# One transfer for all weights, a new order of the poolings in a batch's first tiles, and a last tile without GpSimd, in a dynamic depthwise convolution

## The chip, the cores and the metric

The kernel runs on 1 core of a Trainium2 chip. The metric is the device time of one execution in microseconds (us). An execution is timed from outside; the profiler's span, from the first to the last instruction, is a little shorter.

## The reference

The layer makes its own 3x3 depthwise weights from the mean of its input, separately for each of 4 images, and then convolves with them. Only 4 of the 9 taps are used: the mask keeps the three above and the one to the left.

```python
B, DIM, H, W = 4, 192, 256, 256        # float32
pooled = x.mean(axis=(2, 3))
t = pooled @ w1.T                      # 192 -> 48
t = gamma * (t - running_mean) * rsqrt(running_var + 1e-5) + beta
t = relu(t)
wt = t @ w2.T + b2                     # 48 -> 192 * 9
wt = wt.reshape(b * DIM, 1, 3, 3) * MASK     # MASK: row 0 and the left tap of row 1
out = conv(x.reshape(1, b * DIM, 256, 256), wt, padding 1, groups = b * DIM)
out = out + bias
```

An image can be convolved only when all of it has been pooled. Input and output are 201 MB each.

## The kernel before

An image (the code says batch; they are counted from 0 here, so batch 3 is the last) is 3 groups of 64 channels. A channel's upper and lower half lie in two partitions, so a group fills 128. A tile is 8 image rows of a group, 128 x 2048 numbers, 1 MiB; a group has 16 tiles, a batch 48, the run 192 (`NT`).

Memory holds 24 tiles (`slots`), half a batch. So each image's tiles are read for the pooling, and 26 or 27 of each image's 48 tiles a second time for the convolution. While batch b is convolved, the tiles of batch b + 1 are loaded and pooled: `pass` loads (only pooled, m from 0 to 26, in a ring of 6 places), `keep` loads (pooled and kept, 21 tiles), and `again` loads (second reading). The function `steps` lists which loads SP issues in which tile's turn (`LOADS`); SP runs through that list in order and waits before each load for its place: loads 3 to 5 of the ring wait for the pooling of loads 0 to 2, loads 6 to 8 for the convolution of the batch's tiles 0 to 2, loads 9 and later for the pooling of the load six before (`wait_place`). The function `pools` lists in which tile's turn ScalarE pools a load (`POOLS`): a `pass` load two turns after its issue (`LAG`), the first loads of the batch after next (the last three turns of a batch issue them) in the first turn of the following batch, less those that VectorE pools (`by_dve`).

ScalarE's program for tile n (the loop at the end of its block) is: `start` of tile n + 1 (left tap and bias into the output buffer, after the store that used this buffer before), the poolings of this turn, in a batch's first tile the taps of groups 1 and 2 (`set_taps`), then the store of tile n, when VectorE has finished it. There are 3 output buffers. Engines run their programs in order; a DMA is issued by the queue of the engine in whose program it stands.

TensorE works on the upper 4 rows of a tile: three taps as products with diagonal matrices (`mats`, built by GpSimd from the taps). VectorE does three taps on the lower 4 rows (line 691) and adds TensorE's result to the upper ones (line 713). Between two batches (`net`) TensorE computes the hidden layer from the sums and then the taps: part 0 (group 0) at once, parts 1 and 2 (`net_taps`, 8 columns) behind the first tile's products. The second tile's products wait until ScalarE has copied these taps out of the PSUM memory they share.

The last batch has nothing to pool. Its tiles are divided in another way (from `FIRST_L` on): TensorE does two taps on the upper 4 rows, ScalarE and VectorE the same two on the lower 4 (lines 489 and 691), ScalarE the left tap into a buffer of its own, `z_buf` (line 498), VectorE the last row's `z_buf` (line 721) and the third tap on all rows (line 694), and GpSimd adds `z_buf` for the other 7 rows (line 409); then ScalarE stores the tile. Six output buffers are in use there.

At the very start SP issues 10 tiles of x, then the weights (w1, w2, b2, the four vectors of the normalisation twice, the bias: 14 transfers), the first halo row, and then the other tiles.

Of the kernel before, what the change touches and what calls it, by code (L numbers as in the profile page):

```python
# [12 lines left out]
HID = C // 4  # L13
# [15 lines left out]
RA = 4  # L29
# [32 lines left out]
KH = GPB * TAPS // 2  # L62
PARTS = ((0, TAPS), (TAPS, KH), (KH, GPB * TAPS))
# [55 lines left out]
BEFORE, LOADS = steps()  # L119
LAG = 2  # L120
# [56 lines left out]
def conv_kernel(nc, x, w1, gamma, beta, mean, var, w2, b2, bias, out):  # L177
# [4 lines left out]
    with ExitStack() as ctx:  # L182
# [10 lines left out]
        w1_sb = sb("w1_sb", [P, GPB, HID])  # L193

        w2_sb = sb("w2_sb", [HI + HID + 1, KH, P])
        bias_sb = sb("bias_sb", [P, GPB])
# [6 lines left out]
        bn = sb("bn", [HI + HID, 8])  # L203
# [39 lines left out]
        z_added = sem("z_added")  # L243

# [18 lines left out]
        def stores_of(k, n):  # L263

            return 16 * sum(out_place(m) == k for m in range(n))
# [22 lines left out]
        def _(sp):  # L288
# [56 lines left out]
            def load_halo(g):  # L345
# [4 lines left out]
                else:  # L350
                    sp.wait_ge(cleared, 2)
                sp.dma_start(halo[1:P:2, :], x_rows[g][0, P - 1]).then_inc(halo_in, 16)

            for k, what in enumerate(BEFORE):
                if pair_of(what) == what:
                    load(what)
                if k == 3 * LEAD - 1:
                    sp.dma_start(w1_sb[:, :, :], w1).then_inc(const_in, 16)
                    for j, lo in enumerate((0, HI)):
                        sp.dma_start(w2_sb[lo:lo + HID, :, :], w2[j]).then_inc(const_in, 16)  # L360
                        sp.dma_start(w2_sb[lo + HID:lo + HID + 1, :, :], b2[j]).then_inc(const_in, 16)
                    sp.wait_ge(cleared, 2)
# [13 lines left out]
        CONSTS = 16 * 14  # L376
# [3 lines left out]
        def _(gp):  # L380
            gp.memset(halo[:, :], 0.0).then_inc(cleared, 1)
            gp.memset(bn[:, :], 1.0).then_inc(cleared, 1)
            gp.memset(sums[:, :, :], 0.0).then_inc(cleared, 1)
            gp.memset(h_sb[:, :], 1.0).then_inc(ones_set, 1)
            def matrices(gg, count):
# [3 lines left out]
                for j, k in enumerate(PE_TAPS[:count]):  # L389
                    m = 3 * gg + j  # L390
                    if m >= MATS:
                        if j < 2:
                            gp.wait_ge(ps_full, (gg - 1) * TPG)
                        else:
                            gp.wait_ge(first_tap_done, gg * TPG)
# [5 lines left out]
            for gg in range(FIRST_L // TPG):  # L401
                matrices(gg, 3)

            matrices(FIRST_L // TPG, 2)
            for n in range(FIRST_L, NT):
# [4 lines left out]
                if n % TPG == 4 and n // TPG + 1 < B * GPB:  # L410
                    matrices(n // TPG + 1, 2)

        @block.scalar
        def _(act):
# [86 lines left out]
            act.wait_ge(cleared, 3)  # L501
# [13 lines left out]
            for n in range(NT):  # L515
                b, i = n // TPB, n % TPB
                last_of_batch = i == TPB - 1
                begin = start_last if n + 1 >= FIRST_L else start
# [6 lines left out]
                if i == 0:  # L525
# [6 lines left out]
                elif last_of_batch:  # L532
# [3 lines left out]
                    begin(n + 1)  # L536
                else:
                    store(n)
            for n in range(NT - 2, NT):
                store(n)  # L540

        @block.tensor
        def _(pe):
# [19 lines left out]
            def net(b):  # L563
# [15 lines left out]
                net_taps(b, 0)  # L579

# [8 lines left out]
            for n in range(NT):  # L589
# [18 lines left out]
                def taps_above(r, xr, ks):  # L608

                    nr = xr.shape[1] // W  # L610
                    for k in ks:
                        if t == 0 and r == 0:
# [3 lines left out]
                        elif k == 1:  # L616
                            last = mm(rows(ps, r, r + nr, 1, W), d[1], rows(xr, 0, nr, 0, W - 1), False,
                                      n >= FIRST_L)
# [4 lines left out]
                if n >= FIRST_L:  # L623
# [19 lines left out]
                if i == 0:  # L643
# [7 lines left out]
        def _(dve):  # L651
# [62 lines left out]
            for n in range(FIRST_L, NT):  # L714
# [18 lines left out]
                else:  # L733
                    lo = place(n // TPB, n % TPB) * FREE - W
                    add_tap2(rows(ob, 0, ROWS, 0, W - 1), rows(slots[:, lo:lo + FREE], 0, ROWS, 1, W),
                             rows(ps, 0, ROWS, 0, W - 1), n).then_inc(done, 1)

# [27 lines left out]
```

## Time and profile before

| | |
|---|---|
| runs | 1256.41, 1258.09, 1261.23 us; median 1258.09 |
| the profiled execution, its own time | 1261.1 us |
| its span | 1259.4 us |
| busy: TensorE, VectorE, ScalarE, GpSimd | 989.6, 919.9, 841.7, 206.4 us |
| moved by DMA | 514.47 MB, 409 GB/s over the span |
| the chain that ended last | DMA 59%, VectorE 17%, ScalarE 13%, issue 6%, TensorE 3% |

Busy time is an average over stages: a stage's limit is read from what the chain waits for in it and from the GB/s of that stretch. The chain names for each piece of time the work that the next step waited for. A row of the timeline is a start, a duration, the engine, the line, the operation, what is written and read with its size, and, in brackets, how long the engine was idle before and what ended that; instructions of one kind that follow each other are one row with a count. TensorE's clock (PEclk) is given as the share that was granted: 1.00 is 2.4 GHz, 0.50 is 1.2 GHz.

### The profile page before, as it was taken

How to read it: one execution, taken by the hardware profiler on the slowest of the kernel's cores; microseconds unless marked ns; L12 is line 12 of the kernel's file. 1: busy time of each engine (PE TensorE's matmuls, PEld its weight loads, DVE VectorE, ACT ScalarE, POOL GpSimd, SP SyncE). 2: the span in 40 equal slices, each digit the busy share in tenths (PEclk: the TensorE clock that was granted, in tenths of full speed). 3: DMA queues.
4: the chain of work that ended last, by engine and by line, in shares of the span. 5: the costliest groups of instructions: out<-in, count | busy, mean ns of one | idle time of the engine just before them, and what ended most of it. 6: DMA issues, size and time to landing. Idle time of an engine off the chain costs nothing.

```text
span 1259.4 us, 8114 instructions
## 1 busy us (share of the span) xinstructions
PE 989.6 (79%) x2562; PEld 451.8 (36%) x2562; DVE 919.9 (73%) x791; ACT 841.7 (67%) x845; POOL 206.4 (16%) x89
## 2 busy tenths in 40 slices
PE   0003999897788899899598799988959988888885
PEld 0003543342333544334243354433423334333331
DVE  0000888885778878889487878878947878999997
ACT  6788688732666758864376666984346667777774
POOL 0000000000000000000000000000000004999998
PEclk9999999999799989999899989999979999999998
DMA  8999999999999999999999999999999994999997
GB/s 349 426 421 418 395 410 427 427 426 426 427 426 428 393 358 426 427 428 426 425 427 427 427 399 391 427 427 427 426 426 427 426 418 170 383 426 427 427 426 318
DMA packets 71343, 514.47 MB, mean 409 GB/s; under 512 B 8610, under 2 KB 9506, under 8 KB 9604
## 3 DMA queue, kind: packets, MB, share of 16 engines
q1 hardware_dynamic: 43652, 312.61, 60.1%
q10 hardware_dynamic: 27648, 201.34, 37.9%
q8 instruction: 21, 0.34, 0.1%
q14 instruction: 22, 0.18, 0.0%
HBM read 312.59 MB, written 201.33 MB: 408 GB/s over the span
## 4 chain that ended last, share of the span: by engine, by line
DMA 59%; DVE 17%; ACT 13%; issue 6%; PE 3%; SPq 1%; POOLq 0%; DVEq 0%; ACTq 0%
DMA out_dram<-outs 35%; DMA slots<-x_dram 24%; ACT outs L477 7%; DVE tile_ps L691 5%; ACT slots L433 4%; DVE outs L691 3%; PE tile_ps L545 3%; DVE slots L694 3%; DVE outs L694 3%; DVE tile_ps L721 2%; DVE outs L713 1%; ACT outs L476 1%; SPq L342 1%; DVE slots L728 0%; POOLq L182 0%
## 5 line engine op out<-in xcount | busy, mean ns | idle before, releaser
L545 PE MATMUL tile_ps<-slots,mats 128*128 128x510 f32 (+3 forms) x2156 | 934.7, 588 | 130.9 <-DVE outs L713 104.9
L691 DVE SCALAR_TENSOR_TENSOR outs<-slots,taps,outs 128x1020 f32<-128x1020 f32 (+1 forms) x432 | 553.7, 1282 | 175.3 <-ACT outs L477 164.4
L545 PEld LDWEIGHTS tile_ps<-slots,mats 128*128 128x128 f32 x2156 | 405.2, 193 | 650.6 <-issue 644.3
L433 ACT ACTIVATE slots<-slots 128x2048 f32<-128x2048 f32 x184 | 349.5, 1900 | 99.7 <-DMA slots<-x_dram 99.3
L477 ACT ACTIVATE outs<-slots,bias_sb,taps 128x2040 f32<-128x2040 f32 x144 | 298.5, 2073 | 0.0
L476 ACT ACTIVATE outs<-bias_sb 128x8 f32<-128x8 f32 x144 | 30.6, 213 | 246.2 <-DMA out_dram<-outs 219.8
L713 DVE TENSOR_TENSOR outs<-outs,tile_ps 128x1024 f32<-128x1024 f32 x144 | 174.9, 1214 | 15.4 <-PE tile_ps L545 14.5
L397 POOL TENSOR_SCALAR_AFFINE_SELECT mats<-taps 128x128 f32<-128x128 f32 x33 | 13.8, 439 | 1032.6 <-PE tile_ps L545 556.1
L545 PE MATMUL tile_ps<-w_sb 128*48 128x144 f32 x164 | 26.0, 314 | 117.0 <-ACT tile_ps L430 114.4
L498 ACT ACTIVATE slots<-slots,bias_sb,taps 128x2040 f32<-128x2040 f32 x48 | 99.6, 2075 | 0.0
L409 POOL TENSOR_TENSOR outs<-outs,slots 128x1792 f32<-128x1792 f32 x24 | 96.1, 4006 | 11.7 <-DVE outs L694 11.4
L409 POOL TENSOR_TENSOR slots<-slots 128x1792 f32<-128x1792 f32 x24 | 96.0, 4000 | 3.6 <-DVE slots L694 3.6
L489 ACT ACTIVATE tile_ps<-slots,taps 128x1024 f32<-128x1024 f32 x48 | 53.7, 1118 | 44.9 <-DVE outs L694 23.7
L545 PEld LDWEIGHTS tile_ps<-w_sb 128*48 128x48 f32 x164 | 20.9, 135 | 120.9 <-issue 115.1
L691 DVE SCALAR_TENSOR_TENSOR tile_ps<-slots,taps,tile_ps 128x1020 f32<-128x1020 f32 x48 | 61.3, 1277 | 2.2 <-ACT tile_ps L489 2.2
L694 DVE SCALAR_TENSOR_TENSOR slots<-slots,taps,tile_ps 128x2040 f32<-128x2040 f32 (+2 forms) x26 | 55.9, 2156 | 0.0
L694 DVE SCALAR_TENSOR_TENSOR outs<-slots,taps,tile_ps 128x2040 f32<-128x2040 f32 (+1 forms) x24 | 55.4, 2307 | 0.0
L679 DVE TENSOR_REDUCE group_sums<-sums 128x3 f32<-128x51 f32 x4 | 0.8, 200 | 64.4 <-ACT slots L433 64.4
L433 ACT ACTIVATION_READ_ACCUMULATOR slots<-slots 128x1 f32 x184 | 34.3, 187 | 0.0
L654 DVE TENSOR_SCALAR bn<-bn 112x1 f32<-112x1 f32 x1 | 0.2, 154 | 32.9 <-DMA bias_sb<-bias_dram 32.9
L545 PE MATMUL tile_ps<-halo,mats 128*128 128x255 f32 (+1 forms) x66 | 19.4, 433 | 4.1 <-POOL mats L397 1.5
L721 DVE TENSOR_TENSOR tile_ps<-tile_ps,slots 128x256 f32<-128x256 f32 x48 | 20.7, 432 | 2.5 <-ACT slots L498 0.9
(40 smaller groups left out, 97.4 us busy)
## 6 DMA issues: line engine op xcount, KB each, us to landing
slots<-x_dram SPq DMA_DIRECT2D x283, 1024.0 KB, 18.5
out_dram<-outs ACTq DMA_DIRECT2D x168, 1024.0 KB, 9.2
out_dram<-slots ACTq DMA_DIRECT2D x24, 1024.0 KB, 10.7
slots<-x_dram SPq DMA_DIRECT2D x7, 2048.0 KB, 19.5
halo<-x_dram SPq DMA_DIRECT2D x12, 64.0 KB, 18.8
w_sb<-w_dram SPq DMA_DIRECT2D x2, 144.0 KB
w_sb<-w_dram SPq DMA_DIRECT2D x1, 72.0 KB
w_sb<-b_dram SPq DMA_DIRECT2D x2, 3.0 KB
```

The lines of the kernel that those rows point to most:

```text
L397: gp.affine_select(out=mats[:, m % MATS, :], in_=w.to_broadcast([P, P]), compare_op=ALU.is_equal, fill=0.0, base=0, pattern=[[-1, P]], cha ...
L409: gp.tensor_tensor(ob[:, 0:GR * W], ob[:, 0:GR * W], zb[:, 0:GR * W], ALU.add).then_inc(z_added, 1)
L433: act.activation(x_t, x_t, ACT.Copy, accum_out=to).then_inc(pooled, 1)
L476: act.activation(rows(o, 0, ROWS, 0, 1), bias_sb[:, g:g + 1].to_broadcast([P, ROWS]), ACT.Copy)
L477: act.activation(rows(o, 0, ROWS, 1, W), rows(xt(n), 0, ROWS, 0, W - 1), ACT.Identity, scale=tap(n, 3), bias=bias_sb[:, g:g + 1]).then_inc ...
L489: act.activation(tile_ps[n % 2][:, AF:], x_n[:, AF - W:FREE - W], ACT.Copy, scale=tap(n, 1))\
L498: act.activation(rows(z, 0, ROWS, 1, W), rows(x_n, 0, ROWS, 0, W - 1), ACT.Identity, scale=tap(n, 3), bias=bias_sb[:, g:g + 1]).then_inc(z ...
L545: return nc.tensor.matmul(out_ap, lhsT, rhs, start=start, stop=stop)
L691: return V.scalar_tensor_tensor(o, xr, tap(n, k), o, ALU.mult, ALU.add)
L694: return V.scalar_tensor_tensor(o, xr, tap(n, 2), ps, ALU.mult, ALU.add)
L713: V.tensor_tensor(ob[:, 0:AF], ob[:, 0:AF], ps[:, :], ALU.add).then_inc(done, 1)
L721: V.tensor_tensor(ps[:, GR * W:], ps[:, GR * W:], z_buf(n)[:, GR * W:], ALU.add).then_inc(low_added, 1)
```

## The change

Four edits.

1. All weights lie in one array, 128 x 923 numbers, and come by one transfer into one tile, `weights_sb`; w1, w2, bias and the normalisation's vectors are views of it. GpSimd's clearing of `bn` goes.
2. Poolings: a `pass` load that is issued in one of a batch's first 5 turns (`SOON`) is pooled one turn later instead of two. Of the loads 1 and 2 that are issued in the last turns of the batch before, load 1 stays in the first turn and load 2 is pooled in the second.
3. For the last batch TensorE makes all taps (parts 0, 1, 2) ahead of its first tile, and ScalarE copies parts 1 and 2 behind the start of that tile.
4. The last tile of all: TensorE does three taps on the upper 4 rows, with a third matrix that GpSimd builds some tiles earlier; VectorE three taps on the lower 4 rows, then adds `z_buf` and TensorE's part for the upper rows. GpSimd does not take part. ScalarE stores the lower half, then the upper half (512 KB each).

```diff
@@ poolings @@
-                at[n + LAG if n % TPB < BUSY else n // TPB * TPB + TPB].append(x)
+                if n % TPB < BUSY:
+                    at[n + (1 if n % TPB < SOON else LAG)].append(x)
+                else:
+                    at[n // TPB * TPB + TPB + m - 1].append(x)
@@ SP @@
                 if k == 3 * LEAD - 1:
-                    sp.dma_start(w1_sb[:, :, :], w1).then_inc(const_in, 16)
-                    for j, lo in enumerate((0, HI)):
-                        sp.dma_start(w2_sb[lo:lo + HID, :, :], w2[j]).then_inc(const_in, 16)
-                        sp.dma_start(w2_sb[lo + HID:lo + HID + 1, :, :], b2[j]).then_inc(const_in, 16)
-                    sp.wait_ge(cleared, 2)
-                    for lo in (0, HI):
-                        for i, v in enumerate((gamma, beta, mean, var)):
-                            sp.dma_start(bn[lo:lo + HID, i:i + 1], v.rearrange("(r a) -> r a", a=1))\
-                              .then_inc(const_in, 16)
-                    sp.dma_start(bias_sb[:, :], bias).then_inc(const_in, 16)
+                    sp.dma_start(weights_sb[:, :], weights).then_inc(const_in, 16)
                     load_halo(0)
@@ GpSimd @@
-            for n in range(FIRST_L, NT):
+            for n in range(FIRST_L, NT - 1):
                 ob, zb = out_buf(n), z_buf(n)
                 gp.wait_ge(z_made, n - FIRST_L + 1)
                 gp.wait_ge(done, n + 1)
                 gp.tensor_tensor(ob[:, 0:GR * W], ob[:, 0:GR * W], zb[:, 0:GR * W], ALU.add).then_inc(z_added, 1)
-                if n % TPG == 4 and n // TPG + 1 < B * GPB:
-                    matrices(n // TPG + 1, 2)
+                if n % TPG == 4:
+                    matrices(n // TPG + 1, range(2)) if n // TPG + 1 < B * GPB else matrices(n // TPG, (2,))
@@ ScalarE @@
+            def start_end(n):
...
+                act.wait_ge(z_added, n - FIRST_L - ZS + 1)
+                for o, lo, hi, made in ((ps, RA, ROWS, started), (z_buf(n), 0, RA, z_made)):
+                    act.activation(rows(o, lo, hi, 0, 1), bias_sb[:, g:g + 1].to_broadcast([P, hi - lo]), ACT.Copy)
+                    act.activation(rows(o, lo, hi, 1, W), rows(x_n, lo, hi, 0, W - 1), ACT.Identity, scale=tap(n, 3),
+                                   bias=bias_sb[:, g:g + 1]).then_inc(made, 1)
+
+            def store_end(n):
+                i = n % TPG
+                for lo, hi, last in ((AF, FREE, end_low), (0, AF, end_up)):
+                    act.wait_ge(last, 1)
+                    act.dma_start(out_g[n // TPG][:, i * FREE + lo:i * FREE + hi], out_buf(n)[:, lo:hi])\
+                       .then_inc(stored[out_place(n)], 16)
...
-                if i == 0:
+                if i == 0 and b < B - 1:
                     set_taps(b, 1)
                     set_taps(b, 2)
...
                     begin(n + 1)
+                    if n + 1 == FIRST_L:
+                        set_taps(b + 1, 1)
+                        set_taps(b + 1, 2)
...
-            for n in range(NT - 2, NT):
-                store(n)
+            store(NT - 2)
+            store_end(NT - 1)
@@ TensorE @@
                 net_taps(b, 0)
+                if b == B - 1:
+                    pe.wait_ge(done, b * TPB)
+                    net_taps(b, 1)
+                    net_taps(b, 2)
...
-                if i == 0:
+                if i == 0 and b < B - 1:
                     if b:
                         pe.wait_ge(done, n)
                     net_taps(b, 1)
@@ VectorE @@
-            for n in range(FIRST_L, NT):
+            for n in range(FIRST_L, NT - 1):
...
+            n = NT - 1
+            ob, ps, x_n = out_buf(n), tile_ps[n % 2], xt(n)
+            dve.wait_ge(started, n + 1)
+            add_tap(ps[:, AF:], x_n[:, AF - W:FREE - W], n, 1).then_inc(end_tap1, 1)
+            dve.wait_ge(end_tap1, 1)
+            add_tap(rows(ps, RA, ROWS, 1, W), rows(x_n, RA - 1, ROWS - 1, 0, W - 1), n, 0).then_inc(end_tap0, 1)
...
+            add_tap2(rows(ob, RA, ROWS, 0, W - 1), rows(x_n, RA - 1, ROWS - 1, 1, W), rows(ps, RA, ROWS, 0, W - 1), n)\
+                .then_inc(end_low, 1)
+            dve.wait_ge(z_made, n - FIRST_L + 1)
+            dve.wait_ge(ps_full, n + 1)
+            V.tensor_tensor(ob[:, 0:AF], z_buf(n)[:, 0:AF], ps[:, 0:AF], ALU.add).then_inc(end_up, 1)
```

Three places of the new order. Line numbers are those of each kernel, so the same call has another number in the changed one. First ScalarE at the start of batch 1 (and, alike, batch 2), before: the starts of tiles are the pairs at lines 476 and 477, a pooling is the operation at line 433, the copies of the taps stand at line 454.

```order
L433 ACTIVATE slots,sums<-slots 128x2048 x2
L454 ACTIVATE taps<-tile_ps 128x2
L454 ACTIVATE taps<-tile_ps 128x6
L442 DMA out_dram<-outs 128x2048
L476 ACTIVATE outs<-bias_sb 128x8
L477 ACTIVATE outs<-slots,bias_sb,taps 128x8x255
L442 DMA out_dram<-outs 128x2048
L476 ACTIVATE outs<-bias_sb 128x8
L477 ACTIVATE outs<-slots,bias_sb,taps 128x8x255
L433 ACTIVATE slots,sums<-slots 128x2048
L442 DMA out_dram<-outs 128x2048
L476 ACTIVATE outs<-bias_sb 128x8
```

And in the changed kernel, from the same point:

```order
L438 ACTIVATE slots,sums<-slots 128x2048
L459 ACTIVATE taps<-tile_ps 128x2
L459 ACTIVATE taps<-tile_ps 128x6
L447 DMA out_dram<-outs 128x2048
L481 ACTIVATE outs<-weights_sb 128x8
L482 ACTIVATE outs<-slots,weights_sb,taps 128x8x255
L438 ACTIVATE slots,sums<-slots 128x2048 x2
L447 DMA out_dram<-outs 128x2048
L481 ACTIVATE outs<-weights_sb 128x8
L482 ACTIVATE outs<-slots,weights_sb,taps 128x8x255
L438 ACTIVATE slots,sums<-slots 128x2048 x2
L447 DMA out_dram<-outs 128x2048
```

One of the two poolings ahead of the taps has moved behind the next tile's start, and each of the following tiles has the poolings that the next one had.

Second, TensorE around the first tile of the last batch, before: the tap columns are the products with `h_sb`, `halo` is the row above a group.

```order
L545 MATMUL tile_ps<-w_sb 48x144 x2
L545 MATMUL tile_ps<-h_sb,w_sb 128x1 x4
L545 MATMUL tile_ps<-w_sb 48x144 x2
L545 MATMUL tile_ps<-halo,mats 128x256
L545 MATMUL tile_ps<-halo,mats 128x255
L545 MATMUL tile_ps<-slots,mats 128x256
L545 MATMUL tile_ps<-slots,mats 128x255
L545 MATMUL tile_ps<-slots,mats 128x512
L545 MATMUL tile_ps<-slots,mats 128x2x255
L545 MATMUL tile_ps<-h_sb,w_sb 128x1 x8
L545 MATMUL tile_ps<-slots,mats 128x512
```

And in the changed kernel:

```order
L573 MATMUL tile_ps<-weights_sb 48x144 x2
L573 MATMUL tile_ps<-h_sb,weights_sb 128x1 x12
L573 MATMUL tile_ps<-weights_sb 48x144 x2
L573 MATMUL tile_ps<-halo,mats 128x256
L573 MATMUL tile_ps<-halo,mats 128x255
L573 MATMUL tile_ps<-slots,mats 128x256
L573 MATMUL tile_ps<-slots,mats 128x255
L573 MATMUL tile_ps<-slots,mats 128x512
L573 MATMUL tile_ps<-slots,mats 128x2x255
```

The 8 columns behind the first tile's products stand with the other 4 ahead of them.

Third, VectorE's last two tiles, before:

```order
L694 SCALAR_TENSOR_TENSOR slots<-slots,taps,tile_ps 128x8x255
L691 SCALAR_TENSOR_TENSOR tile_ps<-slots,taps,tile_ps 128x4x255
L721 TENSOR_TENSOR tile_ps<-tile_ps,slots 128x256
L728 COPY slots<-tile_ps 128x8
L694 SCALAR_TENSOR_TENSOR slots<-slots,taps,tile_ps 128x8x255
L691 SCALAR_TENSOR_TENSOR tile_ps<-slots,taps,tile_ps 128x4x255
L721 TENSOR_TENSOR tile_ps<-tile_ps,slots 128x256
L728 COPY slots<-tile_ps 128x8
L694 SCALAR_TENSOR_TENSOR slots<-slots,taps,tile_ps 128x8x255
```

And in the changed kernel:

```order
L723 SCALAR_TENSOR_TENSOR tile_ps<-slots,taps,tile_ps 128x4x255
L753 TENSOR_TENSOR tile_ps<-tile_ps,slots 128x256
L760 COPY slots<-tile_ps 128x8
L726 SCALAR_TENSOR_TENSOR slots<-slots,taps,tile_ps 128x8x255
L723 SCALAR_TENSOR_TENSOR tile_ps<-slots,taps,tile_ps 128x1024
L723 SCALAR_TENSOR_TENSOR tile_ps<-slots,taps,tile_ps 128x4x255
L777 COPY slots<-tile_ps 128x4
L726 SCALAR_TENSOR_TENSOR slots<-slots,taps,tile_ps 128x4x255
L782 TENSOR_TENSOR slots<-slots,tile_ps 128x1024
```

The last tile has two taps on the lower rows in PSUM, then the third tap on these rows alone, and an add of the upper half at the end.

## Rows read from the trace of the kernel before

**Rows 1.** Stretches: busy time by engine, PEclk, DMA share, GB/s in the last column.
```profile
24.00:32.00 8.00, 0.00 (x0) 0.00 (x0) 0.00 (x0) 6.75 (x8) 0.00 (x0) 1.00 0.70 246
128.00:156.00 28.00, 27.06 (x114) 15.07 (x113) 24.36 (x19) 18.88 (x24) 1.32 (x5) 1.00 0.99 392
156.00:176.00 20.00, 20.00 (x48) 8.83 (x47) 15.09 (x14) 15.80 (x17) 0.00 (x0) 1.00 1.01 400
180.00:420.00 240.00, 202.38 (x474) 88.66 (x473) 188.27 (x153) 147.70 (x148) 1.72 (x4) 0.96 1.01 425
426.00:440.00 14.00, 11.62 (x70) 8.51 (x69) 11.67 (x10) 12.35 (x14) 0.78 (x3) 0.88 0.99 383
440.00:458.00 18.00, 15.80 (x44) 7.44 (x43) 9.95 (x9) 7.68 (x11) 1.67 (x2) 0.81 0.93 351
458.00:476.00 18.00, 18.00 (x44) 8.00 (x43) 16.19 (x14) 12.43 (x14) 0.00 (x0) 1.00 0.99 383
738.00:748.00 10.00, 9.77 (x52) 6.69 (x52) 7.52 (x7) 7.25 (x11) 0.78 (x3) 0.83 1.01 409
748.00:760.00 12.00, 10.37 (x34) 5.28 (x34) 6.91 (x6) 4.51 (x8) 2.25 (x2) 0.86 0.98 370
760.00:782.00 22.00, 22.00 (x53) 9.82 (x52) 19.32 (x17) 16.25 (x16) 0.00 (x0) 1.00 1.01 389
1076.00:1236.00 160.00, 140.60 (x324) 58.23 (x323) 155.16 (x159) 124.00 (x117) 154.18 (x41) 1.00 1.01 426
444.00:448.00 4.00, 3.26 (x4) 1.51 (x5) 2.15 (x2) 2.66 (x6) 1.67 (x2) 0.50 0.98 338
```

**Rows 2.** Chain of waits in order of time: start, duration, what was waited for.
```profile
1077.39 1.46 DVE outs L694
1227.78 1.46 DVE outs L694
```

**Rows 3.** Timeline of SP's queue at the start: first weight transfer, next loads.
```profile
4.43 0.49 SPq L358 DMA_DIRECT2D w_sb<-w_dram  x1
20.53 49.18 SPq L342 DMA_DIRECT2D slots<-x_dram  x16
```

**Rows 4.** Timeline of TensorE and ScalarE, first tiles of batches 1 and 2.
```profile
441.03 1.51 PE L545 MATMUL tile_ps<-h_sb,w_sb 49*128 49x1 f32 x16
442.47 1.91 ACT L433 ACTIVATE slots<-slots 128x2048 f32<-128x2048 f32 x1 [2.30 <-DMA slots<-x_dram]
444.74 13.78 PE L545 MATMUL tile_ps<-slots,mats 128*128 128x512 f32 x25 [2.20 <-ACT taps L454]
750.95 9.58 PE L545 MATMUL tile_ps<-slots,mats 128*128 128x512 f32 x18 [1.63 <-ACT taps L454]
```

**Rows 5.** Timeline of ScalarE and SP: a tile's start, a pooling, load 12.
```profile
461.43 0.22 ACT L476 ACTIVATE outs<-bias_sb 128x8 f32<-128x8 f32 x1 [2.67 <-DMA out_dram<-outs]
469.39 1.89 ACT L433 ACTIVATE slots<-slots 128x2048 f32<-128x2048 f32 x1
471.40 0.33 SPq L342 DMA_DIRECT2D slots<-x_dram  x1
```

**Rows 6.** Timeline of TensorE and VectorE, first two tiles of the last batch.
```profile
1050.08 1.51 PE L545 MATMUL tile_ps<-h_sb,w_sb 49*128 49x1 f32 x16
1050.29 0.17 DVE L728 COPY outs<-tile_ps 128x8 f32<-128x8 f32 x1 [0.52 <-PE tile_ps L545]
1052.61 7.95 PE L545 MATMUL tile_ps<-slots,mats 128*128 128x512 f32 x18 [1.01 <-ACT taps L454]
1056.41 0.17 DVE L728 COPY outs<-tile_ps 128x8 f32<-128x8 f32 x1 [1.92 <-PE tile_ps L545]
```

**Rows 7.** Timeline of VectorE, GpSimd and ScalarE's queue at the end.
```profile
1246.60 1.28 DVE L691 SCALAR_TENSOR_TENSOR tile_ps<-slots,taps,tile_ps 128x1020 f32<-128x1020 f32 x1
1246.82 3.97 POOL L409 TENSOR_TENSOR slots<-slots 128x1792 f32<-128x1792 f32 x1 [0.16 <-DVE slots L694]
1254.97 0.34 ACTq L442 DMA_DIRECT2D out_dram<-slots  x1
```

More of the change, by code:

```diff
@@ L62 @@
 KH = GPB * TAPS // 2
+W1, W2 = GPB * HID, KH * P
+WEIGHTS = W1 + W2 + GPB + 8
 PARTS = ((0, TAPS), (TAPS, KH), (KH, GPB * TAPS))
@@ L119 @@
 BEFORE, LOADS = steps()
+SOON = 5
 LAG = 2
@@ L174, with conv_kernel @@
 LEADS = {x: k for k, x in enumerate(x for b in range(1, B) for x in [("pass", b, m) for m in range(LEAD)] if by_dve(x))}
-def conv_kernel(nc, x, w1, gamma, beta, mean, var, w2, b2, bias, out):
+def conv_kernel(nc, x, weights, out):
     x_g = x.rearrange("b (g c) (h r) w -> (b g) (c h) (r w)", c=CG, h=2)
@@ L243, in conv_kernel @@
         z_added = sem("z_added")
+        end_tap1 = sem("end_tap1")
+        end_tap0 = sem("end_tap0")
+        end_low = sem("end_low")
+        end_up = sem("end_up")
         def slot(s):
@@ L263, in stores_of @@
         def stores_of(k, n):
-            return 16 * sum(out_place(m) == k for m in range(n))
+            return sum(16 if m < NT - 1 else 32 for m in range(n) if out_place(m) == k)
         def z_buf(n):
@@ L381, in _, with matrices @@
             gp.memset(halo[:, :], 0.0).then_inc(cleared, 1)
-            gp.memset(bn[:, :], 1.0).then_inc(cleared, 1)
             gp.memset(sums[:, :, :], 0.0).then_inc(cleared, 1)
             gp.memset(h_sb[:, :], 1.0).then_inc(ones_set, 1)
-            def matrices(gg, count):
+            def matrices(gg, which):
                 b, g = gg // GPB, gg % GPB
                 gp.wait_ge(taps_set, TAPS_SET * b + (1 if g == 0 else TAPS_SET))
-                for j, k in enumerate(PE_TAPS[:count]):
-                    m = 3 * gg + j
+                for j in which:
+                    k, m = PE_TAPS[j], 3 * gg + j
                     if m >= MATS:
@@ L401, in _ @@
             for gg in range(FIRST_L // TPG):
-                matrices(gg, 3)
-            matrices(FIRST_L // TPG, 2)
-            for n in range(FIRST_L, NT):
+                matrices(gg, range(3))
+            matrices(FIRST_L // TPG, range(2))
+            for n in range(FIRST_L, NT - 1):
                 ob, zb = out_buf(n), z_buf(n)
@@ L499, in start_last @@
                                bias=bias_sb[:, g:g + 1]).then_inc(z_made, 1)
-            act.wait_ge(cleared, 3)
+            def start_end(n):
+                g = n % TPB // TPG
+                s, lands = conv_load(n)
+                act.wait_ge(landed[s], lands)
+                act.wait_ge(done, n - 1)
+                x_n, ps = xt(n), tile_ps[n % 2]
+                act.wait_ge(z_added, n - FIRST_L - ZS + 1)
[9 more added lines that the diff above has]
+                       .then_inc(stored[out_place(n)], 16)
+            act.wait_ge(cleared, 2)
             first = BEFORE[:TPB]
@@ L517, in _ @@
                 last_of_batch = i == TPB - 1
-                begin = start_last if n + 1 >= FIRST_L else start
+                begin = start_end if n + 1 == NT - 1 else start_last if n + 1 >= FIRST_L else start
                 if not last_of_batch:
@@ L611, in taps_above @@
                     for k in ks:
-                        if t == 0 and r == 0:
+                        if t == 0 and r == 0 or n == NT - 1:
                             pe.wait_ge(mats_built, 3 * gg - max(gg - FIRST_L // TPG, 0) + k + 1)
```

41 lines of the change are left out of this document (26 added, 15 removed).

## The prediction

> **What bounds the kernel now.** I read the stretches table first, since its last column (GB/s of all DMA) shows in which stage the transfers are the limit [rows 1]. Away from the starts of batches it stands at 425 GB/s (180 to 420 us), and at 426 in most of the last batch; I take 426 as what the queues can move. So until the last batch the kernel is worth its bytes, and a change gains only where that column sags: 246 GB/s at 24 to 32 us, and less than 426 in the first tiles of each batch.
>
> The last batch differs. The chain of waits, read next, has a VectorE link in every tile there, 36 tiles from 1077.39 to 1227.78, so 4.18 us each [rows 2], and VectorE is busy 155.16 of 160 us [rows 1]. The transfers run at 426 GB/s beside it, but they are not on the chain. This stage is worth 48 tiles of 4.18 us plus a tail, and only its two ends can give.
>
> Idle DMA time is length × (1 − GB/s ÷ 426). At the start: 8 × (1 − 246/426) = 3.4 us. First batch: 2.2 (128 to 156) and 1.2 (156 to 176). Second: 1.4, 3.2, 1.8 (426 to 440, 458, 476). Third: 0.4, 1.6, 1.9 (738 to 748, 760, 782). Together 13.7 us in three batches.
>
> **Start: the weights.** SP issues from 4.43 us the 14 small transfers and the first halo row, and comes to the next load of x only at 20.53 [rows 3]. The x loads issued ahead of them are some 10.5 MB, or 24.6 us at 426 GB/s, so the queue runs low at about 27 us; the sag follows. With one transfer the next loads are issued about 10 us before the queue could run dry, so the sag goes. What is added: 128 × 923 × 4 B = 473 KB instead of 378 KB, 0.1 MB or 0.2 us. Gain 3.4 − 0.2 = 3.2. Bounds: if its 3.7 KB rows move at half the rate it takes 2.2 us instead of 1.1, and the gain is 2.0; at best the whole 3.4. The bytes before the network's start are DMA-limited to the last load, so this gain stays.
>
> **Poolings.** Two things move, as the ScalarE rows of the change show. First, the pooling of load 2 of the next batch leaves the first tile of batches 1 and 2 (counted from 0). There it waits 2.30 us for its load and begins at 442.47, and ScalarE's copy of taps 1 and 2 stands behind it; TensorE had their values ready at about 442.5 (441.03 + 1.51) and waits 2.20 us for the copy, to 444.74 [rows 4]. Without it the taps can be set at about 442.7 and TensorE starts some 1.7 us earlier. In the third batch the same wait of TensorE is 1.63 [rows 4], of which about 1.2 goes. TensorE then ran at the lower clock, 1.2 of 2.4 GHz (0.50 granted at 444 to 448 [rows 1]), so that 25 matmuls took 13.78 us [rows 4], against 53 in 22 us at the granted clock of 1.00 [rows 1]: about 3 us more. The fall came after the idle time, so it may go too, but I count it only in the range. What is late next: the pooling now stands in the second tile, so the load that waits for its place (load 5) is issued about 2.6 us later. I therefore take 60% of the idle time of the middle stretches (3.2 + 1.6 = 4.8): 2.9 us.
>
> Second, loads 3 to 9 are pooled one tile earlier, in three batches. SP may issue load 12 only when load 6 is pooled: at 469.39 to 471.3 in ScalarE's order, and SP issues at 471.40 [rows 5]. In the new order it stands one tile start and one store ahead of that, so it should come one tile (5 to 6 us) earlier, and the loads behind it too. That fills the late stretches (1.2 + 1.8 + 1.9 = 4.9). I take three quarters: 3.7 us. The early stretches (2.2 + 1.4 + 0.4) wait for loads that nothing here moves: 0.
>
> Sum of the poolings: 6.6. Bounds: 1.5, if the later load 5 and waits of ScalarE for landings eat most; 9.7, all idle time but the early stretches.
>
> The price is that ScalarE stands in order: a pooling a tile earlier may wait for its load, and the tile's store and the next tile's start wait behind it. I cost it at nothing, because ScalarE waited for a store at these points anyway (2.67 us at 461.43 [rows 5]) and the loads are issued earlier too. If that cover is gone each such wait costs up to 2.30, as the one above.
>
> **All taps ahead of the last batch.** TensorE now does the 8 tap columns, 1.51 us at 1050.08 [rows 6], before the batch's first tile instead of behind it. So the first tile's matmuls end 1.5 us later, and VectorE's last step of it, which waits for them at 1050.29, starts at 1051.8. The second tile's matmuls start at once, not after 1.01 us of waiting for ScalarE [rows 6], so at 1051.6 instead of 1052.61. VectorE's last step of the second tile stood at 1056.41, after 1.92 of waiting for TensorE; now VectorE itself is the limit: 1051.8 plus one tile of 4.18 is 1056.0. Gain 0.4. Between −1.5 (TensorE's clock falls in the longer row of narrow matmuls) and +1.5.
>
> **Tail.** GpSimd's pass over the last tile goes. The tile before it keeps its pass, 1246.82 to 1250.79 [rows 7], and its store comes next. VectorE starts the last tile at 1246.60 as before; three multiply-adds at 1.28 [rows 7], a narrow copy and an add of 1024 columns (taken as 1.3) end at about 1251.9. The two half stores are thus issued behind that store, by 1252. Before, the last store was issued at 1254.97 and the span ended 4.4 us later [rows 7]: 2.46 for 1.05 MB at 426 GB/s, and 2.0 fixed. Now three stores with 2.1 MB follow 1250.8: 2.0 + 4.9 gives 1257.7, against 1259.4. Gain 1.7; the DMA queue, not VectorE, is late next. If the halves did not queue, 1252 + 2.0 + 1.23 = 1255.2 and the gain is 4.2, the upper bound; if the fixed 2.0 is paid once more, −0.3.
>
> The last batch's 426 GB/s were reached with whole stores of 1 MiB, and no row here shows halves; I count on the full rate, since the halves are queued behind another store. The Trainium skill (DMA: Bandwidth & Descriptors, section Bandwidth) speaks against the split: it tells to batch transfers to at least 1 MiB for 75% of peak. By 75% of the full rate, as an estimate from that page, the 2.1 MB would take 6.6 us instead of 4.9 and the tail would give nothing.
>
> **Sum.** 3.2 + 6.6 + 0.4 + 1.7 = 11.9 us against the profiled execution, 1259.4 in its span and 1261.1 by its own time: 1249.2. The median of the runs shown is 1258.09, so 1246.2 from there. The profiled one had stretches at half clock, part of whose cost I count as gained and which another run may not have had; I take 1247.
>
> **Rivals.**
> (a) The poolings give nothing: the idle time only moves, because load 5 is later and freed places, not poolings, hold SP. For it: the early stretches show such idle time. Against: load 12 was issued within 0.2 us of its pooling's end. Then 3.2 + 0.4 + 1.7 = 5.3: 1253.
> (b) The single transfer's rows and the half stores are slow: 2.0 and −0.3 in place of 3.2 and 1.7. For it: no row here shows 3.7 KB rows or half stores. Against: the sag at 24 to 32 us held many transfers of a few bytes, these are neither. Gain 8.7: 1249.4; with poolings at half their value 5.4, 1252.7; middle 1251. The page's rule named above would land here.
> (c) More than I count: TensorE's clock does not fall, all idle time but the early stretches goes (9.7), the last batch gains 1.5, the tail 2.5: 3.2 + 9.7 + 1.5 + 2.5 = 16.9, so 1241.
> (d) Slower: ScalarE, in order, waits for the landing of each load that is pooled early. In the old place one pooling waited 2.30 us [rows 4]; a tile (5 to 6 us) earlier, loads that are issued no sooner could hold it some 6 us. If loads 8 and 9 do so in three batches, 36 us are lost, less what five tiles per batch have to spare: 312 us from 426 to 738 for 48 tiles are 6.5 a tile, and 12 matmuls at 22 us for 53 take 5.0 [rows 1], so 1.5 × 5 × 3 = 22. The 14 us left against the other gains of 5.3 make 1267. From 9 us of such waits per batch (27 = 22 + 5.3) the change loses. Against: loads 6 to 8 wait for places that TensorE's second tile frees, and that starts sooner.
>
> **Chances.** Forecast 0.60, its own range 1243 to 1251; (a) 0.15; (b) 0.11; (c) 0.10; (d) 0.04. The range 1241 to 1253.5 leaves out (d), half of (c) and the worse part of (a). About 0.5%, 6.3 us, is what a measurement of this kernel can tell from no change: under 1251.8 is faster. The forecast lies there nearly whole (0.58), (c) 0.10, two thirds of (b) 0.07, a quarter of (a) 0.04: 0.79. Slower, above 1264.4, holds most of (d): 0.03. The rest is the same: 0.18.
>
> **What would show it.** Right: 24 to 32 us at about 420 GB/s; the pooling of the last load ends about 3 us earlier; TensorE's second tile of batches 1 and 2 starts within 0.6 us of the tap columns' end; 458 to 476 and 760 to 782, shifted, above 410 GB/s; the last batch still at 4.18 us a tile; no GpSimd pass after the last but one tile, and the end about 7 us after that pass. Wrong: ScalarE idle for a DMA into the slots in the first six tiles of a batch, GB/s as low as before there, or a last store that lands 4 us or more after the one ahead of it.

## The result, and the profile after

| | before | after |
|---|---|---|
| median of 16 runs each, us | 1260.89 (1256.41 to 1263.18) | 1255.97 (1252.72 to 1259.17) |
| ratio, 95% interval | | 0.9961 (0.9952 to 0.9971) |
| profiled execution, own time / span | 1261.1 / 1259.4 | 1255.37 / 1253.4 |

The change gains 4.9 us (3.7 to 6.1), 0.4%, not the 11.9 of the sum, and 1255.97 lies above the range, which ended at 1253.5. The forecast named 0.5% as what can be told from no change: by that bound the two kernels are the same.

The stretches of the changed kernel that answer to [rows 1], shifted with the batches (columns as there, GB/s last):

```profile
24.00:32.00 8.00, 0.00 (x0) 0.00 (x0) 0.15 (x1) 6.74 (x8) 0.00 (x0) 1.00 1.01 424
153.00:173.00 20.00, 20.00 (x48) 8.83 (x47) 16.65 (x14) 16.30 (x17) 0.00 (x0) 1.00 1.01 397
436.00:454.00 18.00, 17.64 (x51) 8.52 (x51) 15.68 (x14) 13.05 (x16) 2.43 (x2) 1.00 0.99 380
454.00:472.00 18.00, 18.00 (x43) 7.98 (x42) 13.57 (x12) 15.57 (x16) 0.00 (x0) 1.00 1.01 426
753.00:775.00 22.00, 22.00 (x53) 9.82 (x52) 18.74 (x16) 17.49 (x19) 0.00 (x0) 1.00 1.00 419
1069.00:1229.00 160.00, 140.49 (x323) 57.85 (x321) 155.27 (x157) 123.43 (x115) 154.55 (x44) 1.00 1.01 425
```

Nearly every sign that the forecast named is there: 424 for 246 at the start (SP issues the next load at 5.55 us, not at 20.53 as in [rows 3]), 426 and 419 for 383 and 389 in the late stretches, the second tile of batch 1 0.36 us behind its tap columns. Yet most of the gain isn't. So the profiles were cut at four marks: ScalarE's first hidden-layer step (the start), its fourth one (three batches later), the end of VectorE's last step on the last batch's second tile, and that on the last tile but one. From the third mark to the fourth, 45 tiles, all profiles below take 187.8 to 188.1 us, one 188.85. The kernels under the second row are those of the experiments. Times are in us; the clock is TensorE's granted clock from the second mark to the third:

| kernel | start | three batches | last batch's first two tiles | clock there | end | ratio (95%) |
|---|---|---|---|---|---|---|
| before | 129.76 | 914.55 | 14.51 | 1.00 | 12.69 | 1 |
| after | 126.66 | 910.04 | 17.16 | 0.80 | 11.58 | 0.9961 (0.9952–0.9971) |
| e1_weights_alone | 126.39 | 910.91 | 15.30 | 0.89 | 12.66 | 0.9978 (0.9961–0.9994) |
| e1_pool_alone | 129.77 | 915.53 | 15.54 | 0.89 | 12.68 | 1.0009 (0.9991–1.0028) |
| e1_taps_alone | 129.68 | 913.89 | 15.55 | 0.89 | 12.66 | 1.0019 (1.0002–1.0036) |
| e1_no_taps | 126.49 | 912.08 | 15.53 | 0.89 | 11.70 | 0.9960 (0.9941–0.9980) |
| e2_no_pool | 126.55 | 913.19 | 17.17 | 0.80 | 11.63 | 0.9971 (0.9956–0.9987) |
| e2_no_tail | 126.39 | 913.97 | 15.49 | 0.89 | 12.66 | 0.9961 (0.9948–0.9973) |
| e2_weights_tail | 126.33 | 913.77 | 17.77 | 0.76 | 11.19 | 0.9953 (0.9940–0.9965) |
| e2_warm | 126.44 | 920.93 | 20.50 | 0.70 | 11.78 | 1.0008 (0.9993–1.0024) |
| e3_pool_short | 126.34 | 909.59 | 14.51 | 1.00 | 11.69 | 0.9936 (0.9915–0.9958) |
| e3_fill | 126.44 | 912.43 | 16.17 | 0.89 | 11.68 | 0.9972 (0.9959–0.9984) |
| e3_no_warm | 126.43 | 912.01 | 16.80 | 0.80 | 11.53 | 0.9957 (0.9942–0.9972) |
| e4_whole_store | 126.53 | 913.45 | 16.72 | 0.81 | 11.45 | 0.9963 (0.9947–0.9979) |

From before to after: −3.1, −4.5, +2.65, −1.1; the last batch's tiles still take 4.18 us (187.95 ÷ 45), as in [rows 2]. The loss of 2.65 arises in the last batch's first tile: VectorE is done with it 13.0 us behind the hidden layer instead of 8.5, and the second tile wins back 1.8. The changed kernel's timeline there, TensorE and VectorE, to set against [rows 6]:

```profile
1037.10 2.95 PE L573 MATMUL tile_ps<-h_sb,weights_sb 49*128 49x1 f32 x24
...
1047.16 0.17 DVE L760 COPY outs<-tile_ps 128x8 f32<-128x8 f32 x1 [5.01 <-PE tile_ps L573]
```

and the stretch in between, with PEclk third from the end:

```profile
1038.80:1045.60 6.80, 6.80 (x21) 5.06 (x21) 1.72 (x2) 6.05 (x8) 0.16 (x1) 0.50 0.27 110
```

TensorE's granted clock is 0.50 (1.2 of 2.4 GHz) for 6.8 us, and VectorE waits 5.01 us for it, against 0.52 before. In all fourteen profiles the time of these two tiles goes with the clock: 14.51 us where it stood at 1.00, 15.3 to 16.2 at 0.89, 16.7 to 17.2 at 0.80 or 0.81, 17.77 at 0.76, and 20.50 at 0.70, there with added work. Seven of the kernels give TensorE the same work there (before, e1_weights_alone, e1_pool_alone, e1_no_taps, e2_weights_tail, e3_pool_short, e4_whole_store). Among them a fall of the clock costs 0.8 to 3.3 us, which nothing behind it makes good.

"Start" is the same to 0.4 us and "end" to 0.6 us in all profiles with the same edit; the two columns between them differ by several us among kernels that are alike there.

### The profile page after: what moved, and what is told of

The parts are those of the page before. It is cut to its first block, busy times and chain, and to the rows that moved or that the text cites. A ratio compares the mean times of both kernels' runs of the same rounds, so it can differ in the third digit from the quotient of the medians.

```text
span 1253.4 us, 8111 instructions
## 1 busy us (share of the span) xinstructions
PE 990.5 (79%) x2566; PEld 452.9 (36%) x2566; DVE 920.9 (73%) x792; ACT 841.1 (67%) x846; POOL 204.5 (16%) x88
## 4 chain that ended last, share of the span: by engine, by line
DMA 59%; DVE 19%; ACT 14%; issue 5%; PE 2%; SPq 0%; DVEq 0%; ACTq 0%
DMA out_dram<-outs 38%; DMA slots<-x_dram 21%; ACT outs L482 8%; DVE tile_ps L723 5%; ACT slots L438 5%; DVE outs L723 4%; DVE outs L726 3%; DVE slots L726 3%; PE tile_ps L573 2%; DVE tile_ps L753 2%; DVE outs L745 1%; ACT outs L481 1%; SPq L355 0%; DVE outs L760 0%; DVE slots L760 0%
## 5 line engine op out<-in xcount | busy, mean ns | idle before, releaser
L482 ACT ACTIVATE outs<-slots,weights_sb,taps 128x2040 f32<-128x2040 f32 x144 | 298.4, 2072 | 0.0
L481 ACT ACTIVATE outs<-weights_sb 128x8 f32<-128x8 f32 x144 | 30.5, 212 | 244.1 <-DMA out_dram<-outs 233.0
L573 PE MATMUL tile_ps<-weights_sb 128*48 128x144 f32 x164 | 26.1, 317 | 115.8 <-ACT tile_ps L435 111.3
L503 ACT ACTIVATE slots<-slots,weights_sb,taps 128x2040 f32<-128x2040 f32 x47 | 97.6, 2077 | 0.0
L414 POOL TENSOR_TENSOR slots<-slots 128x1792 f32<-128x1792 f32 x23 | 92.1, 4004 | 3.4 <-DVE slots L726 3.3
L573 PEld LDWEIGHTS tile_ps<-weights_sb 128*48 128x48 f32 x164 | 21.3, 137 | 119.5 <-issue 111.3
L723 DVE SCALAR_TENSOR_TENSOR tile_ps<-slots,taps,tile_ps 128x1020 f32<-128x1020 f32 (+1 forms) x49 | 62.7, 1279 | 2.3 <-ACT tile_ps L494 2.3
L726 DVE SCALAR_TENSOR_TENSOR slots<-slots,taps,tile_ps 128x2040 f32<-128x2040 f32 (+3 forms) x26 | 54.8, 2116 | 0.0
```

Of the source, the lines that this page charges most:

```text
L414: gp.tensor_tensor(ob[:, 0:GR * W], ob[:, 0:GR * W], zb[:, 0:GR * W], ALU.add).then_inc(z_added, 1)
L481: act.activation(rows(o, 0, ROWS, 0, 1), bias_sb[:, g:g + 1].to_broadcast([P, ROWS]), ACT.Copy)
L482: act.activation(rows(o, 0, ROWS, 1, W), rows(xt(n), 0, ROWS, 0, W - 1), ACT.Identity, scale=tap(n, 3), bias=bias_sb[:, g:g + 1]).then_inc ...
L503: act.activation(rows(z, 0, ROWS, 1, W), rows(x_n, 0, ROWS, 0, W - 1), ACT.Identity, scale=tap(n, 3), bias=bias_sb[:, g:g + 1]).then_inc(z ...
L573: return nc.tensor.matmul(out_ap, lhsT, rhs, start=start, stop=stop)
L723: return V.scalar_tensor_tensor(o, xr, tap(n, k), o, ALU.mult, ALU.add)
```

## Experiments

**One part at a time.** Four kernels: the changed one without the tap edit, and the kernel before with one edit each (tap edit; poolings; transfer of the weights). The edits, each alone:

```diff
--- taps
-                if i == 0:
+                if i == 0 and b < B - 1:
                     set_taps(b, 1)
...
--- poolings
-                at[n + LAG if n % TPB < BUSY else n // TPB * TPB + TPB].append(x)
+                if n % TPB < BUSY:
+                    at[n + (1 if n % TPB < SOON else LAG)].append(x)
+                else:
+                    at[n // TPB * TPB + TPB + m - 1].append(x)
--- weights
+                    sp.dma_start(weights_sb[:, :], weights).then_inc(const_in, 16)
```

> The changed kernel with the taps of the last batch made as before (parts 1 and 2 behind the first tile). Theory (the tap edit costs): in the changed kernel's profile TensorE's clock fell to half ahead of the last batch's first tile, and its second tile ended 17.2 us after the hidden layer's step instead of 14.5; with the old order it should be 14.5 again and the clock 1.00 there, so the time is 2.7 us (0.2%) under the changed kernel: ratio to before 0.994. Rival (the fall is a matter of the run, and the missing gain is in the poolings): same time as the changed kernel, ratio 0.996, and half clock there now and then.

> The kernel before with the tap edit alone. Theory (it costs): 2.7 us slower, ratio 1.002, half clock between the tap columns and the last batch's first tile. Rival (neutral, the fall is a matter of the run): the forecast's 0.4 us gain, ratio 1.000, full clock there as in the kernel before.

> The kernel before with the poolings' edit alone. Theory (profile against profile: 3.3 in batch 1, 1.2 in batch 2, nothing in batch 0): 4.5 us gain, ratio 0.9964, most of it between the hidden layer's steps of batches 1 and 2. Forecast: 6.6, ratio 0.9948. Rival (the gain of the single profile was half-clock stretches that come and go): 1 to 2, ratio 0.999.

> The kernel before with the single weight transfer alone. Theory and forecast: 3.1 to 3.2 us gain that stays to the end, ratio 0.9975, the first hidden layer's step at 126.7 instead of 129.8. Rival (given back later, since the later stages are paced by something that does not shift): that step earlier, the end not: ratio 1.000.

Measured: the weights give 2.8 us (0.8 to 4.9), the poolings nothing, the tap edit costs 2.4 (0.3 to 4.5); without it the changed kernel is the same (0.9960), as the rival had it, and its clock falls too (0.89). The stretches of batch 1 whose idle time the poolings were to fill, with the poolings moved alone:

```profile
441.00:459.00 18.00, 17.64 (x56) 8.47 (x55) 14.08 (x13) 13.70 (x16) 2.20 (x2) 1.00 0.88 318
459.00:477.00 18.00, 18.00 (x44) 8.00 (x43) 14.89 (x13) 13.81 (x13) 0.00 (x0) 1.00 1.01 427
```

and with the weights alone, no pooling moved:

```profile
436.00:454.00 18.00, 17.64 (x55) 8.47 (x54) 13.91 (x12) 9.37 (x12) 2.21 (x2) 1.00 1.00 375
454.00:472.00 18.00, 18.00 (x44) 8.00 (x43) 16.32 (x14) 16.03 (x17) 0.00 (x0) 1.00 1.01 426
```

The late stretch is full with the poolings moved (427) and without (426); the middle one is worse with them (318 against 375) in these two profiles; the changed kernel's own has 380 there. Two loads show why. SP's timeline with the poolings alone, load 5 and load 12 (hidden layer at 433.42):

```profile
449.87 0.33 SPq L346 DMA_DIRECT2D slots<-x_dram  x1
...
466.43 0.33 SPq L346 DMA_DIRECT2D slots<-x_dram  x1
```

The same two with the weights alone (hidden layer at 427.88):

```profile
438.78 0.33 SPq L352 DMA_DIRECT2D slots<-x_dram  x1
...
465.47 0.33 SPq L352 DMA_DIRECT2D slots<-x_dram  x1
```

The DMA view of load 12 with the poolings alone, us from issue to landing last:

```profile
slots<-x_dram SPq DMA_DIRECT2D x1, 1024.0 KB, 20.8
```

and with the weights alone:

```profile
slots<-x_dram SPq DMA_DIRECT2D x1, 1024.0 KB, 15.6
```

Behind its hidden layer load 12 is issued at 33.0 instead of 37.6 us, 4.6 earlier, and lands at 53.8 instead of 53.2: it only stands 5.2 us longer in a queue that is full by then (the late stretch, at 427 GB/s, begins 25.6 us behind the hidden layer). Load 5, whose place the moved pooling frees, is issued at 16.5 instead of 10.9, 5.5 us later, in the stretch where the queue runs low.

The other profiles bear this out, e2_warm and e3_pool_short left aside, as their batch starts hold more products or shorter poolings. Load 12 of batch 1 is issued 30.8 to 33.7 us behind the hidden layer in the four kernels with the poolings moved, and 35.9 to 39.3 in the eight without. It lands at 53.0 to 54.6 us in the four and at 51.9 to 55.8 in the eight. "Three batches" is 912.9 us on average in the four and 913.0 in the eight. The idle DMA time, worked out as in the forecast, from 6 us ahead of the hidden layer to 44 us behind it, in batches 1 and 2 together, is 9.3 us on average in the four and 8.7 in the eight. The changed kernel's own profile is the lowest of all twelve, 5.6 us; the three others with the poolings moved have 9.6 to 11.6.

**All but one part.** The same edits taken out of the changed kernel: the poolings, the last tile, and poolings and taps together (weights and last tile are left).

```diff
--- no_tail
-                begin = start_end if n + 1 == NT - 1 else start_last if n + 1 >= FIRST_L else start
+                begin = start_last if n + 1 >= FIRST_L else start
...
-            store_end(NT - 1)
+            store(NT - 1)
```

> The changed kernel with the poolings alone put back. Theory: within 1 us of the whole change, 0.996 to 0.997, with batches 1 and 2 of 303 to 304 us each in its profile where TensorE shows half clock at their start. Rival: 2 to 4.5 us behind it, 0.998 to 0.9995.

> The changed kernel with the last tile as before (GpSimd's addition, one store). Both theories: 1.1 us behind the whole change by the two profiles (11.58 against 12.69 us from the last tile but one of the 16-row groups to the end), so 0.997; the forecast's own 1.7 us would make it 0.9975. The end of the span is then 12.7 us behind tile 190.

> The changed kernel with both the poolings' places and the tap columns put back as before: only the single transfer of the weights and the new last tile are left. Theory now (after the first four runs): poolings 0, taps 0 to -1, single transfer 2.8 to 3.1, last tile 1.1; so this kernel gains 3.9 to 4.2 us on 1260.5, a ratio of 0.9967 to 0.9969, no worse than the whole change (0.9961). Rival: the poolings do give 2 to 4.5 us, and only together with the earlier start; then this kernel stands 2 to 4 us behind the whole change, a ratio of 0.998 to 0.9995.

Measured: weights and last tile alone are as good as all four (0.9953). Poolings, from the three pairs that differ in them alone (1.0009 − 1, 0.9961 − 0.9971, 0.9960 − 0.9953): mean +0.0002 ± 0.0011 if the intervals are taken as independent, so 0.3 us slower, ± 1.5. Taps in the same way (+0.0019, +0.0001, +0.0018): +0.0013 ± 0.0011, 1.6 us slower, ± 1.4. Without the last tile's edit the medians show no loss (0.9961); its 1.1 us is under what they tell, but "end" has it in every profile: 11.2 to 11.8 with two stores, 12.66 to 12.69 without the edit.

**TensorE's clock.** Is the half clock behind a hidden layer what is lost, and can it be kept up? Wide products (144 columns) among the tap columns; then, on weights and last tile alone, five of them ahead of the hidden layer; and the four that follow it taken out.

```diff
--- warm, in net_taps
+                    if (k - first) % 3 == 2 and k + 1 < end:
+                        keep_warm(taps_ps[part][:, 256:], 1)
--- fill, in net
+                            if b and not lo:
+                                keep_warm(taps_ps[0], 5)
                             pe.wait_ge(pooled, ORDER["keep", b, KEEP - 1] + 1)
--- no_warm, in net
-                keep_warm(taps_ps[0], 2)
...
-                keep_warm(hid_ps, 2)
```

> The changed kernel with one product of 144 columns behind every third single-column product of the taps (into unused columns of the same bank; 19 products more in a batch, some 2 us of TensorE at full clock), so that TensorE has wide work between hidden layer and first tile. Theory: the granted clock then stays at full from the hidden layer on, the 24 tap columns of the last batch take 1.5 us instead of 2.95 without the added products, tile 144 is done some 3 to 4 us earlier behind the hidden layer than the 13.0 of the changed kernel, and as the distance from tile 145 to tile 190 is 187.9 us in every profile so far, the end comes 2 to 3 us earlier: 0.994. Rival 1: the added products cost as much as the clock returns, tile 145 stays 15.5 to 17 us behind the hidden layer, 0.996. Rival 2: the clock falls all the same (these products do not hold it), and the kernel is 1 to 2 us slower, 0.997.

> Single transfer of the weights and new last tile only, and five products of 144 columns (ten matmuls, 1.35 us at full clock) put between the group sums and the last two poolings' columns, where TensorE was idle for 1.1 to 1.9 us ahead of each later hidden layer. Theory: TensorE's pause there is what the fall of its clock follows; the granted clock then stays at full behind the hidden layers, the last batch's first tiles come 3 us earlier (tile 144 done 8.5 to 10 us behind the hidden layer instead of 12.4), and the whole gains 2 to 4 us: 0.992 to 0.994. Rival: the clock falls all the same, as it did with more products behind the hidden layer, and the kernel stays at 0.995 to 0.997.

> Single transfer of the weights and new last tile only, without the four products of 144 columns that follow each hidden layer (1.1 us at full clock, 2.2 at half). Theory: TensorE's time between hidden layer and first tile counts almost one for one in every batch, as 19 products more made the batches 3 to 4.5 us longer; if the clock does no worse than now, each of the three later batch starts gains 1 to 1.5 us and the whole 3 to 4: 0.992. Rival: without them the clock falls oftener or for longer and gives it back, 0.995 to 0.999.

A product is two matmuls here, 0.27 us at full clock, so the 19 cost 5.1 us, not 2. The theory was wrong. The last batch's start with the products among the taps (busy PE first, PEclk third from the end):

```profile
1046.10:1059.70 13.60, 13.35 (x60) 10.31 (x61) 3.21 (x4) 7.52 (x13) 0.54 (x2) 0.50 0.19 77
```

With the fill, about the last hidden layer (1038.87) and in the second tile:

```profile
1030.00:1042.00 12.00, 11.75 (x83) 8.88 (x82) 9.38 (x10) 9.25 (x14) 0.54 (x2) 1.00 0.66 274
1047.10:1050.50 3.40, 3.34 (x4) 1.50 (x5) 1.91 (x3) 3.03 (x3) 2.97 (x1) 0.50 0.00 0
```

With the products among the taps the clock stood at 0.50 for 13.6 us of nearly unbroken work; the kernel lost 6 us against the changed one, and its three batches took 920.93 us, 5 us and more above all others. With the fill the clock held at the last hidden layer and fell 8 us behind it, after a wait of 1.01 us for ScalarE's taps, and the kernel was no faster (0.9972, against 0.9953 without the fill). Nor was it with the four products gone (0.9957). So 5.1 us more of TensorE's work at each batch's start lost 6 us in all, but 1 us less gave nothing that can be measured. What a fall costs at the last batch's start is in the table above, 0.8 to 3.3 us; what a clock that never fell would give over the whole run, no run shows.

**The poolings' work taken away.** On weights and last tile alone, the seven or eight poolings in a batch's first six tiles read one row; the rest of these tiles is left out of the sums.

```diff
+                    x_t = x_t[:, 0:W] if short else x_t
                     act.activation(x_t, x_t, ACT.Copy, accum_out=to).then_inc(pooled, 1)
...
-                    pool(what)
+                    pool(what, i < 6)
```

> Single transfer of the weights and new last tile only (0.9953), and in it the nine poolings that stand in a batch's first six tiles read one row of 256 elements instead of the whole tile (the sums leave out the rest), so each takes some 0.4 us instead of 2.1. Theory: the poolings of these tiles are not on the path: the transfers run below their full rate in the first 24 us behind a hidden layer, where the loads that wait for these poolings are not yet due, and the loads that come earlier only stand longer in a queue that is full from then on. So batches 0 to 2 keep their 301.5 to 306 us, the whole stays within 1.5 us of 0.9953 (0.9945 to 0.9965), while the loads and the halo behind the hidden layer are issued several us earlier. Rival: ScalarE's poolings hold up the first tiles, as the forecast had it; with some 15 us of ScalarE less in each of three batch starts the batches get 2 to 3 us shorter each, the whole 6 us or more, 0.9905 or lower.

Measured 0.9936, 2.1 us (−1.0 to 5.2) from the same kernel with whole poolings: between the two expectations, nearer the first, and 0.9905 is excluded. ScalarE's timeline at the start of batch 1's fourth tile, with short poolings:

```profile
451.96 0.22 ACT L479 ACTIVATE outs<-weights_sb 128x8 f32<-128x8 f32 x1 [8.61 <-DMA out_dram<-outs]
```

and with whole ones:

```profile
449.29 0.21 ACT L478 ACTIVATE outs<-weights_sb 128x8 f32<-128x8 f32 x1 [6.96 <-DMA out_dram<-outs]
```

What ScalarE saves it waits here: the tile may start only when the store that used its output buffer has landed (three buffers go round). It starts 22.6 us behind the hidden layer with short poolings and 21.5 with whole ones, so no earlier.

**The last store.** The last tile written by one store behind VectorE's last step instead of two halves.

```diff
-                for lo, hi, last in ((AF, FREE, end_low), (0, AF, end_up)):
-                    act.wait_ge(last, 1)
-                    act.dma_start(out_g[n // TPG][:, i * FREE + lo:i * FREE + hi], out_buf(n)[:, lo:hi])\
+                act.wait_ge(end_low, 1)
+                act.wait_ge(end_up, 1)
+                act.dma_start(out_g[n // TPG][:, i * FREE:(i + 1) * FREE], out_buf(n))\
```

> Single transfer of the weights and new last tile only, the last tile written by one store of 1 MiB behind VectorE's last step instead of two halves. By the profiles of the split, the last tile but one's store is still under way when VectorE ends, so the halves wait in the queue for it and then move 4096-byte packets at some 400 GB/s; the whole store waits there too and moves 8192-byte packets at 426. Theory: the split gives nothing; the end of the span stays 11.2 to 11.8 us behind the 190th tile's landmark (11.2 to 11.8 with halves, 12.7 before), and the whole stays at 0.994 to 0.9965. Rival: the first half's early start is what the new tail lives on; then the end comes 0.5 to 1.2 us later, 12.2 to 12.7 us behind that landmark, and the ratio is 0.996 to 0.9975.

The split gives nothing: "end" is 11.45 with one store and 11.2 to 11.8 with two. The changed kernel's timeline that answers to [rows 7], GpSimd's last pass, VectorE's last step and the half stores:

```profile
1241.96 3.97 POOL L414 TENSOR_TENSOR slots<-slots 128x1792 f32<-128x1792 f32 x1 [0.17 <-DVE slots L726]
1245.70 1.21 DVE L782 TENSOR_TENSOR slots<-slots,tile_ps 128x1024 f32<-128x1024 f32 x1
1246.34 2.12 ACTq L523 DMA_DIRECT2D out_dram<-slots  x2
```

and a stretch in which the halves move:

```profile
1249.50:1251.50 2.00, 0.00 (x0) 0.00 (x0) 0.00 (x0) 0.00 (x0) 0.00 (x0) 0.50 1.01 403
```

They move at 403 GB/s, 95% of 426. The Trainium skill (DMA: Bandwidth & Descriptors, section Bandwidth) asks for 1 MiB a transfer for 75% of peak; here transfers of 512 KB, queued behind another store, lost 5%.

## Why the prediction was wrong, step by step

- **Weights, 3.2.** Right: the stretch is at 424, and "start" came 3.1 to 3.4 us earlier in all eleven profiles with the edit.
- **Poolings, 6.6: the step that failed.** Measured a gain of −0.3 ± 1.5, where the lower bound was 1.5. Its movements came: TensorE's second tile waits 0.36 and 0.78 us for its taps in batches 1 and 2 (the forecast named 0.6), and load 12 is issued 5.4, 8.5 and 7.4 us earlier behind the hidden layers of batches 0 to 2. In that pair of profiles it also lands 2.1 to 2.8 us earlier, but not in the four kernels with the poolings moved against the eight without. The step from there to the time failed. The idle time was read from one execution's GB/s and put down to the poolings; in batch 1 the weights-only kernel has over half of it gone (375 and 426 for 351 and 383) with no pooling moved, and the poolings-only kernel has nearly all of it, in one stretch instead of two. It was rival (a), at 0.15, with its own reason: the idle time only moves, because load 5 is later (5.5 us in those two kernels and 1.3 in the changed kernel against before; the forecast had 2.6). What spoke against (a), load 12 issued right behind its pooling [rows 5], was true, but said nothing of when load 12 lands. The gain of 5.3 in rival (a), taken from the measured 1260.89, would give 1255.6, close to the 1255.97; that is in part luck, as its taps and tail were off by 2.0 and 0.6.
- **Poolings' price, nothing.** Right for the reason given: ScalarE waits for stores there anyway, and still does (3.47 and 1.71 us at 447.13 and 454.81 in the changed kernel).
- **Taps, 0.4 (−1.5 to 1.5).** A gain of −1.6 ± 1.4 by the runs, so the step from the waits to a gain failed too. In the profile the first tile's last step came 10.5 us behind the hidden layer (1047.16), the forecast had 7.5. The clock fell there, as the lower bound had it, but that the longer row of narrow columns brings the fall is not shown: it fell in the first 20 us there in all five profiles with the edit and in seven of nine without it. Before's, from which the step was worked, is one of the two others. At like clock the 0.4 is in no profile: at 0.89 the two tiles take 15.55 and 15.49 us with the edit, 15.30, 15.54 and 15.53 without; at 0.80 they take 17.16 and 17.17 with it, 16.72 without (e4_whole_store).
- **Tail, 1.7.** 1.1. VectorE ended at 1246.9, 5.2 us behind its start on the tile, as worked out. The span ended 7.5 us behind GpSimd's pass instead of 6.9. At 403 GB/s the two halves take 2.6 us, not 2.46, which is 0.14 of that; the rest is not accounted for.
- **The base.** The 1247 was set from runs shown with a median of 1258.09; 31 and 23 runs of the kernel before had 1260.3 and 1261.3. From the 1260.89 of the sixteen runs above the sum gives 1249.0, so 2 of the 9 us by which 1247 missed are the base.

The parts as measured (3.3 + 1.1 − 0.3 − 1.6 = 2.5) fall short of the 4.9 of the whole; with ± 1.5 and ± 1.4 on two of them and ± 1.2 on the whole the gap is within the errors, just. Whether the tap edit costs anything beside the others (0.9961 with it, 0.9960 without) stays open, and so does which of the two, weights and last tile alone (0.9953) or all four edits, is faster.

## What to carry to other kernels

Idle time of a saturated queue is worth what the transfer behind it lands earlier, not what it is issued earlier: follow a load from issue to landing, and look whether the queue is full when it would arrive. One profile's low stretch that comes with a clock fall is a sample, not a budget; gains at the two ends of this kernel were the same in every profile, those between them were not. Where an engine waits for a buffer to come free, as ScalarE here, work taken off it turns into that wait.

## What the runs showed of the hardware

The granted clock behind a batch's last products differed between executions in which TensorE had the same work: in the last batch's first two tiles it was 1.00 on average in the kernel before and in e3_pool_short, 0.89 in e1_weights_alone, 0.81 in e4_whole_store and 0.76 in e2_weights_tail. In the changed kernel it was 0.50 for 6.8 us, though TensorE had waited alike ahead of it (1.71 and 1.21 us before, 1.67 and 1.28 after). In e2_warm it stayed at 0.50 through 13.35 us of work in 13.6, and in the filled kernel it fell 5 us behind a stretch with TensorE busy 11.75 of 12 us: filling one pause did not settle it.
